# Scaling node rows in place in eight pages, each loaded, scaled and stored in turn

### Which function is being tuned?

```python
def gcn_conv(x, W, b, src, dst, n_nodes):
    h = x @ W
    deg = segment_sum(jnp.ones_like(src, dtype=h.dtype), dst, num_segments=n_nodes) + 1.0
    dinv = jax.lax.rsqrt(deg)
    norm = dinv[src] * dinv[dst]
    msg = h[src] * norm[:, None]
    agg = segment_sum(msg, dst, num_segments=n_nodes)
    agg = agg + h * (dinv * dinv)[:, None]
    return agg + b
# x: (50000, 128) f32; layer 1: 128 -> 256, relu, layer 2: 256 -> 128; then the gated layer and batch norm
```

### Which lines change?

The four pages for x and the four for the result become eight pages `s_xo`. A streamed group is loaded into its page, scaled in place by ACT and stored from it. SP loads group t once the store of group t - 8 has landed, and issues the store of group t - 5 behind it (before: t - 3). Kept groups use the same eight pages in the same order; ACT and DVE wait for the store of group g - 8 alone, and the wait at group 44 for all 44 scaled groups is gone. SP's loop over the 54 kept loads is written out, with constant addresses. The loads' four semaphores become eight, shared with those of the final stage, and the counts waited for later follow.

```diff
--- before.py
+++ after.py
@@ -388,8 +388,7 @@
             left = iter(pages)
             return [[next(left)[:, 0:GN] for _ in range(n)] for n in counts]
 
-        s_x, s_o = names(4, 4)
-        s_all = s_o + s_x
+        s_xo, = names(8)
         a_x, a_xb, a_t, a_T, a_h0, a_h1, a_g, a_r, a_xt, a_dq = names(4, 4, 2, 2, 2, 2, 4, 4, 2, 2)
         n_r, n_z, n_T, n_h = names(4, 4, 4, 4)
         n_m = pages[18:26]
@@ -436,6 +435,7 @@
 
 
         x_in, s_st = sems("x_in", 4), sems("s_st", 4) + sems("sst_oiny", 4)
+        s_in = x_in + sems("sin_oiny", 4)
         s_done, s_half, kept_in = sem("s_done"), sem("s_half"), sem("kept_in")
         landed = sems("landed", 4)
         a_st = sems("a_st", 4)
@@ -450,7 +450,7 @@
         c_sgs, c_oh, c_agg, c_aT, c_pr, c_pz, c_pi, c_rs, c_zs, c_t1, c_t2, c_ns, c_ds, c_zd, c_hh, c_sqs = (
             sem("c_" + k) for k in "sg oh agg aT pr pz pi rs zs t1 t2 ns d zd hh sqs".split())
         bn_v, bn_r, bn_ok = sem("bn_v"), sem("bn_r"), sem("bn_ok")
-        o_iny, o_st = sems("o_iny", 4) + s_st[4:], n_mst
+        o_iny, o_st = s_in[4:] + s_st[4:], n_mst
         o_q, o_tr, o_s6, o_sd, o_dq, o_var, o_root, o_rs, o_oo = (sem("o_" + k) for k in "q tr s6 sd dq var root rs oo".split())
 
         W_LOADS = 15
@@ -458,27 +458,19 @@
 
         ROUND = 16 * FREE // 4
 
-        def scaled_in(g):
-
-            return s_all[g.slot(8) if g.kept else g.slot(4)]
-
-        def scaled_st(g):
-
-            return s_st[g.slot(8) if g.kept else g.slot(4)]
-
-        def scaled_freed(g):
-
-            first = FREE + (g.slot(8) - FREE) % 8
-            return g.i * 16 - 16 * (first // 8) + (ROUND if g.slot(8) < 4 else 0) if g.kept else g.dma_freed(4)
+        def scaled_loaded(k):
+
+            return 16 * len(range(k, FREE, 8))
 
         def scaled_stored(k):
 
-            return 16 * len(range(FREE + (k - FREE) % 8, NG, 8))
+            return 16 * len(range(k, NG, 8))
 
         def wait_scaled_stored(eng):
 
             for k in range(8):
-                eng.wait_ge(s_st[k], (ROUND if k < 4 else 0) + scaled_stored(k))
+                eng.wait_ge(s_st[k], scaled_stored(k))
+
 
         def messages_stored(k):
 
@@ -594,23 +586,23 @@
             sp.dma_start(b2_row[:], b2.partition_broadcast(P)).then_inc(w_loaded, 16)
             sp.dma_start(bm_row[:], bmsg.partition_broadcast(P)).then_inc(w_loaded, 16)
 
-            with sp.Fori(0, KEPT) as i:
-                sp.dma_start(keep[:, bass.ds(i * GN, GN)], x[bass.ds(i + FREE, 1)].rearrange("a p n -> (a p) n")).then_inc(kept_in, 16)
+            for i in range(KEPT):
+                sp.dma_start(keep[:, i * GN:(i + 1) * GN], x[i + FREE:i + FREE + 1].rearrange("a p n -> (a p) n")).then_inc(kept_in, 16)
 
 
             def scale(group_of):
                 if (g := group_of(0)) and not g.kept:
-                    k = g.slot(4)
-                    wait(sp, s_done, g.freed(4))
-                    sp.dma_start(s_x[k], group_of_table(x, g)).then_inc(x_in[k], 16)
-                if g := group_of(3):
+                    k = g.slot(8)
+                    wait(sp, s_st[k], g.dma_freed(8))
+                    sp.dma_start(s_xo[k], group_of_table(x, g)).then_inc(s_in[k], 16)
+                if g := group_of(5):
                     done, half = in_register(sp, g.done()), in_register(sp, g.done() - FREE)
                     wait(sp, s_done, done)
                     if g.kept:
                         wait(sp, s_half, half)
-                    sp.dma_start(group_of_table(XP, g), scaled_in(g)).then_inc(scaled_st(g), 16)
-
-            run_pass(sp, scale, 3, unroll=8)
+                    sp.dma_start(group_of_table(XP, g), s_xo[g.slot(8)]).then_inc(s_st[g.slot(8)], 16)
+
+            run_pass(sp, scale, 5, unroll=8)
             sp.wait_ge(ready, 1)
             general_clear(sp, 0, SUM, D, lambda: wait_scaled_stored(sp))
 
@@ -830,14 +822,14 @@
                     if g.fixed and g.index == U - 1:
                         act.wait_ge(run_steps, 1)
                         nc.scalar.activation(win_q[0:NG], win_deg[0:NG], ACT.Sqrt).then_inc(run_steps, 1)
+                    k = g.slot(8)
                     if not g.kept:
-                        wait(act, x_in[g.slot(4)], g.dma(4))
-                    elif g.fixed and g.index == FREE:
-                        wait(act, s_done, FREE)
-                    wait(act, scaled_st(g), scaled_freed(g))
+                        wait(act, s_in[k], g.dma(8))
+                    else:
+                        wait(act, s_st[k], g.dma_freed(8))
                     for j in range(3 if g.kept else 0, J):
                         own = slice(j * D, (j + 1) * D)
-                        last = nc.scalar.activation(scaled_in(g)[:, own], kept(g, j * D, D) if g.kept else s_x[g.slot(4)][:, own],
+                        last = nc.scalar.activation(s_xo[k][:, own], kept(g, j * D, D) if g.kept else s_xo[k][:, own],
                                                     ACT.Copy, scale=DINV[:, bass.ds(g.index * J + j, 1)])
                     last.then_inc(s_done, 1)
 
@@ -1104,11 +1096,10 @@
 
             def scale(group_of):
                 if g := group_of(0):
-                    if g.fixed and g.index == FREE:
-                        wait(dve, s_done, FREE)
-                    wait(dve, scaled_st(g), scaled_freed(g))
+                    k = g.slot(8)
+                    wait(dve, s_st[k], g.dma_freed(8))
                     for j in range(3):
-                        last = nc.vector.tensor_scalar(scaled_in(g)[:, j * D:(j + 1) * D], kept(g, j * D, D),
+                        last = nc.vector.tensor_scalar(s_xo[k][:, j * D:(j + 1) * D], kept(g, j * D, D),
                                                        DINV[:, bass.ds(g.index * J + j, 1)], None, ALU.mult)
                     last.then_inc(s_half, 1)
 
@@ -1186,7 +1177,7 @@
                 if g := group_of(1):
                     k = g.slot(4)
                     if not g.kept:
-                        wait(dve, x_in[k], g.dma(4) + ROUND)
+                        wait(dve, x_in[k], g.dma(4) + scaled_loaded(k))
                     wait(dve, a_rs, g.freed(4))
                     nc.vector.tensor_tensor(by_tile(a_xb[k]), by_tile(kept(g) if g.kept else a_x[k]), row_b2, ALU.add).then_inc(a_xbs, 1)
 
@@ -1517,7 +1508,7 @@
                 if g := turn_of(1):
                     k = g.slot(8)
                     out_bank = bank[k]
-                    wait(pe, o_iny[k], g.dma(8) + (scaled_stored(k) if k >= 4 else 0))
+                    wait(pe, o_iny[k], g.dma(8) + (scaled_loaded(k + 4) if k < 4 else scaled_stored(k)))
                     wait(pe, o_oo, g.freed(8))
                     for part in (o_y[k], o_t[g.slot(4)]):
                         if part is o_t[g.slot(4)]:
```

### What does the profiler show before the change?

How to read it: one execution, slowest core, us unless ns; L and a number is a source line. 1 busy time by engine, 2 the same in 40 slices (tenths; PEclk the granted TensorE clock), 3 DMA queues, 4 the chain that set the end, 5 groups by cost and what they waited for, 6 DMA issues and landing times.

```text
span 1836.3 us, 35153 instructions
## 1 busy us (share of the span) xinstructions
PE 1510.5 (82%) x7678; PEld 1050.6 (57%) x7678; DVE 1393.1 (76%) x4668; ACT 1177.6 (64%) x2912; POOL 1045.4 (57%) x1014
## 2 busy tenths in 40 slices
PE   6300899999999948888888886999999999996665
PEld 3100677777777746777776664555555555554554
DVE  7817688888888846677677663688888888887997
ACT  6683354555444525666666555677777777776999
POOL 4001776777777456666666663666666666643443
PEclk9655899999999968999999998899999999998998
DMA  7899699987777736777766664677775444446997
GB/s 252 274 340 346 219 306 312 306 286 254 256 255 249 246 100 220 256 263 246 244 205 197 201 198 159 217 225 230 232 225 153 130 128 128 125 135 226 405 405 298
DMA packets 246940, 433.94 MB, mean 236 GB/s; under 512 B 41831, under 2 KB 44108, under 8 KB 246848
## 3 DMA queue, kind: packets, MB, share of 16 engines
q1 hardware_dynamic: 218160, 393.40, 62.4%
q0 software_dynamic: 28688, 39.54, 9.3%
HBM read 274.13 MB, written 178.01 MB: 246 GB/s over the span
## 4 chain that ended last, share of the span: by engine, by line
PE 54%; DVE 22%; issue 10%; DMA 4%; another core or an unknown queue 4%; ACT 3%; DVEq 2%; POOL 1%; SPq 1%; ACTq 0%; POOLq 0%
PE bank L1458 8%; PE bank L1493 5%; PE bank L1495 5%; PE bank L1507 5%; PE bank L1497 5%; PE bank L1499 4%; PE bank L1472 4%; PE bank L1500 4%; DVE page L1182 4%; PE bank L1475 4%; DVE gath L1325 4%; PE bank L1466 3%; PE bank L1433 3%; PE bank L1441 2%
## 5 line engine op out<-in xcount | busy, mean ns | idle before, releaser
L761 POOL DMA_INDIRECT gath<-MT,ROWI x294 | 325.3, 1107 | 203.9 <-PE bank L1507 115.1
L761 POOL DMA_INDIRECT gath<-XP,ROWI x294 | 325.2, 1106 | 202.6 <-DMA XP<-page 73.6
L761 POOL DMA_INDIRECT gath<-G,ROWI x294 | 295.6, 1006 | 181.6 <-issue 65.6
L1441 PEld LDWEIGHTS bank<-w_sb,page 128*128 128x128 f32 x1568 | 191.7, 192 | 57.9 <-issue 51.5
L853 ACT ACTIVATE page<-bank,b_sb 128x512 f32<-128x512 f32 x196 | 124.6, 691 | 137.0 <-remote 79.2
L1458 PE MATMUL bank<-gath,onehot 128*128 128x128 f32 x1176 | 173.4, 300 | 34.3 <-DMA gath<-G,ROWI 14.5
L1441 PE MATMUL bank<-w_sb,page 128*128 128x128 f32 x1568 | 195.6, 276 | 7.0 <-issue 6.4
L1433 PE MATMUL bank<-page,w_sb 128*128 128x512 f32 x392 | 190.7, 609 | 7.8 <-DVE page L1163 6.2
L861 ACT ACTIVATE page<-bank,DINV 128x128 f32<-128x128 f32 x392 | 113.0, 381 | 113.0 <-remote 91.4
L1425 PE MATMUL bank<-onehot,gath 128*128 128x170 f32 (+1 forms) x588 | 104.3, 313 | 87.7 <-DMA gath<-XP,ROWI 86.5
L1458 PEld LDWEIGHTS bank<-gath,onehot 128*128 128x128 f32 x1176 | 153.5, 207 | 37.1 <-issue 35.7
(11 more groups left out here) (223 smaller groups left out, 3446.0 us busy)
## 6 DMA issues: line engine op xcount, KB each, us to landing
page<-YT SPq DMA_DIRECT2D x196, 256.0 KB, 9.1
MT<-page SPq DMA_DIRECT2D x98, 260.0 KB
XP<-page SPq DMA_DIRECT2D x98, 256.0 KB, 3.1
page<-in_xT SPq DMA_DIRECT2D x98, 256.0 KB
page<-DQ SPq DMA_DIRECT2D x98, 256.0 KB
G<-page SPq DMA_DIRECT2D x98, 256.0 KB
OWN<-page SPq DMA_DIRECT2D x98, 256.0 KB
page<-OWN SPq DMA_DIRECT2D x98, 256.0 KB
```

Source lines behind the costliest of these rows:

```text
L761: nc.gpsimd.indirect_dma_start(gath[k][:, w, 0:width], None, rows, bass.IndirectOffsetOnAxis(ap=ROWI[:, at:at + 1], axis=0), bounds_check= ...
L1441: last = nc.tensor.matmul(bank[6 + k][:, j * D:(j + 1) * D], rows[k][:, j * P:(j + 1) * P], w2_sb[:, h, :], start=(h == 0), stop=(h == 1))
```

### What were the times without the change?

| | |
|---|---|
| median of three runs | 1840.32 us (1837.74 to 1842.49) |
| the profiled execution | 1838.23 us, span 1836.3 us |
| busy, share of span | PE 82%, DVE 76%, ACT 64%, PEld 57%, POOL 57% |
| DMA | 433.94 MB, mean 236 GB/s |
| ACT's scaling of streamed groups | first 66.5 us, last 133.9 us |
| ACT's scaling of kept groups | first 134.3 us, last 167.9 us |
| SP's issues of keep loads | first 9.2 us, last 57.4 us |

### Did it help?

About level: a run takes 0.15% more time than it did.

Over 34 runs of each the kernel after takes 1841.13 us and the kernel before 1837.79 us; the ratio is 1.0015, interval 1.0009 to 1.0021. By the ratio it is slower by 2.8 us (0.0015 x 1837.79), by the two medians by 3.3 us; a gain of 2 us was forecast. The time lies in the forecast range and within 0.3%; the direction is wrong.

What follows compares the result with a forecast made beforehand. The DMA engines were taken to bound the scaling stage, 66.5 to 168 us, so only its edges would move: -1.5 - 0.6, about -2 us, giving 1838 us, range 1830 to 1846; within 0.3% had chance 0.60.

Steps and rivals of the forecast that it cites:

- the written-out keep loads gain nothing: Before the scaling: SP issued the last keep load at 57.4 us, paced by transfers; first scaling waited for DINV; no gain.
- the kept groups are bound by the DMA engines and stay as they are: Scaling stage, behind the streamed groups: 54 kept groups stored at 386 GB/s, DMA share 1.02; stretch would not shrink.
- Two more loads in the queue save 1.5 us: Before ACT's first scaling: six loads queued instead of four, 0.52 MB more at 361 GB/s, about 1.5 us saved.
- The border fills up, 0.6 us: Streamed-to-kept border, 132 to 138 us: DVE no longer waits for all 44 groups; half of a 1.2 us gap counted.
- The way to slower: Streamed groups: loads wait for stores issued three turns earlier; at 5.62 us per store, 15 us more, 1853 us; slower 0.16.

### Why was the prediction wrong?

The main cause of the slowdown is the half of the change that was dismissed: SP's loop over the loads of the 54 kept groups, written out. They crowded small gathers that DVE waits for on its way to DINV, and the first scaling waits for DINV. Alone this edit took the kernel to 1.0020 of its time before (1.0011 to 1.0028); the eight shared pages alone gave 0.9998 (0.9985 to 1.0011).

- *The step that failed: the written-out keep loads gain nothing, since the transfers pace them and the first scaling waits for DINV, not for them.* The first scaling did wait for DINV. But the step asked only who waits for the loads, not who shares the DMA engines with them, and the pace was misread. In the loop SP took 0.87 us per load; written out it issued all 54 in 34.4 us instead of 48.5, and from 12 to 20 us the engines ran at share 1.04 and 372 GB/s instead of 0.93 and 297. In the same stretch three small gathers fetch destination rows for DVE. The last, issued at 14.95 us, landed 6.9 us later instead of 4.8, and DVE's wait for it grew from 1.4 to 3.4 us. Behind this wait DVE makes more of the one-hots from which PE counts the degrees for DINV, so PE did 10 matmuls instead of 19 from 20 to 28 us, and the first scaling started at 68.7 us instead of 66.5.
- With the loads written out but held until those gathers had landed, the kernel took 0.9996 of its time before (0.9986 to 1.0005), 0.0024 or 4.4 us less than without the hold. The last gather then landed within 2.7 us, and the first scaling started at 63.4 us instead of 67.6. That shows the cause. The loads had time to spare: done by 60 us in the kernel after, they left the DMA queue empty until 70.
- The trace points to queueing, not to slower packets: the gathers' 144 packets took the engines 6.4% of 12 to 24 us before, 6.0% after and 7.5% with the hold, nearly the same, but the first of them began at 14.8, 16.7 and 14.1 us. The Trainium skill, DMA: Bandwidth & Descriptors, section Latency and other measured facts, gives HBM's access latency as 0.2 us on average and 2 us at high load. The trace does not bear this out as the cause here: the last gather took 4.2 us longer after than with the hold, and the packets themselves no longer.
- The delay costs more where TensorE's clock falls. PE had gone short of work; its granted clock was 0.50 (1.2 GHz) from about 25 to 28 us before and from about 25 to 32 us after, and 1.00 (2.4 GHz) throughout with the loads held. This agrees with the Trainium skill, TensorE: Matmul & The Clock Gate, section What's actually happening: the throttled state is the default, and activity releases it. Of all eight traces, the two without a fall (loads held; shared pages alone) have the first scaling at 63.4 and 64.1 us, the six with one at 66.5 to 68.7, the kernel before among these. So 2.2 us is the difference of one pair of traces; the ratios carry the verdict.
- *Also assumed: the kept groups are bound by the DMA engines and stay as they are.* They took 34.9 us instead of 33.6. SP's pass over eight stores, 42 instructions of the same kinds, lasted 5.75 us instead of 5.49, with a hole in the DMA traffic in each. Putting 47 instructions that wait for nothing ahead of that loop in the kernel before did the same (5.74 us, kept groups 34.6 us). With the stores written out eight took 5.42 us, so before, SP's pass was barely longer than the DMA engines needed. The loss is 1.0 to 1.3 us of the stage, but no timed ratio shows it by itself.
- *Two more loads in the queue save 1.5 us.* Nothing of it was seen: with the shared pages alone the streamed groups took 67.1 us, against 65.9 to 67.7 in the four traces with separate pages. The ratio, 0.9998 (0.9985 to 1.0011), does not exclude a gain of that size. *The border fills up, 0.6 us*: it did, 367 GB/s instead of 311 in 132 to 138 us, but only with the store five groups behind the load (280 GB/s with three), and it is too little to be told in the times.
- *The way to slower: a load waits for a store issued only three turns earlier, 15 us if every store takes 5.62 us.* It did not happen: stores took a median of 3.1 us before and after, and issuing them two turns earlier left the ratio at 1.0021 (1.0011 to 1.0031). That a slowdown came at all was not for this reason, and that the time lies in the range 1830 to 1846 is luck: no term of the sum held the cause, which was small against the range.

### What carries over to other kernels?

Transfers that nobody waits for still set when others land. Before making them denser, look for small transfers in the same stretch that an engine waits for, and hold the bulk behind them if it has time to spare. When two edits come in one change, ask of each what it shares with the critical path, not only whether it lies on it.

### What was not expected of the hardware?

- Held until three small gathers had landed, and issued from 17.6 us instead of 8.9, the 54 loads of 256 KB were still all issued by 48.9 us, and the kernel took 0.0024 less than without the hold. Against the kernel before, 0.9996 (0.9986 to 1.0005) is no clear gain.
- The same loop on SP, 42 instructions for eight stores of 256 KB, has a pass of 5.49 us (two traces) or 5.73 to 5.75 us (five) depending on where it lies in the program: written out, the keep loads take 47 more instructions ahead of it, the same number as the idle ones. The Trainium skill, Runtime: NRT & Kernel Launch, section Instruction fetch mechanics, says that a branch to a target outside the window held on chip forces a DMA fetch. The trace does not show that here: one instruction transfer in 145 to 165 us after, where the loop went round more than three times, and none before. What in the place makes the pass longer stays open.
- The wait for the small gathers varies: DVE started on what they fetch at 21.4 to 21.8 us in the four traces with the loads written out and not held, at 19.7, 19.8 and 21.3 us in the three with the loop. In the last of these GpSimd took 2.00 us over the last gather's issue instead of 0.96.
